# Reordering one batch of attention: late scores ahead of the turned outputs and heads, middle halves together

**Profiler page.** One profiled execution on the slowest core, in us unless ns is written; L12 is line 12 of the kernel. 1 busy time (PEld: TensorE's weight loads), 2 busy tenths in 40 slices (PEclk: granted clock), 3 DMA queues, 4 the chain that ended last, 5 costly groups with the idle time before them and its releaser, 6 DMA issues.

```text
span 249.6 us, 11299 instructions
## 1 busy us (share of the span) xinstructions
PE 227.4 (91%) x4477; PEld 120.0 (48%) x4478; DVE 209.8 (84%) x799; ACT 216.6 (87%) x316; POOL 49.8 (20%) x95
## 2 busy tenths in 40 slices
PE   7559989999999999999999999898989999998970
PEld 2233555656646556556456465464623222223970
DVE  3899998999999999999999999833634887999992
ACT  2595989999999999999999999898857789886784
POOL 8010120311311113113111231120110000000772
PEclk9797999999999999999999999999999999999995
DMA  4305395183543544515605614471201656570145
GB/s 120 95 1 58 73 145 117 46 129 85 125 109 84 128 99 110 126 49 135 146 27 126 156 34 105 106 89 20 70 0 42 127 122 134 129 168 3 42 127 168
DMA packets 58253, 23.55 MB, mean 94 GB/s; under 512 B 42961, under 2 KB 56177, under 8 KB 58225
## 3 DMA queue, kind: packets, MB, share of 16 engines
q1 hardware_dynamic: 57936, 23.16, 42.6%
q10 hardware_dynamic: 288, 0.02, 0.1%
HBM read 4.96 MB, written 2.10 MB: 28 GB/s over the span
## 4 chain that ended last, share of the span: by engine, by line
PE 76%; DVE 10%; ACT 5%; issue 4%; DMA 2%; POOL 0%; ACTq 0%; DVEq 0%
PE O L661 12%; PE O L648 11%; PE S L780 9%; PE M L431 4%; PE M L696 4%; PE S L529 4%; PE S L519 3%; PE M L682 3%; PE S L574 3%; PE S L550 3%; PE O L668 3%; PE S L821 3%; DMA qk<-parts 2%; PE S L790 2%; ACT h L1049 2%
## 5 line engine op out<-in xcount | busy, mean ns | idle before, releaser
L959 ACT ACTIVATE probs_late<-S 128x1024 f32<-128x1024 f32 x64 | 62.3, 1028 | 6.3 <-PE S L550 4.8
L959 ACT ACTIVATE probs_past<-S 128x1024 f32<-128x1024 f32 x64 | 62.6, 1044 | 0.5 <-PE S L519 0.3
L648 PE MATMUL O<-probs_past,values 128*32 128x512 f32 x256 | 35.2, 619 | 5.5 <-DVE qk L1262 2.7
L1640 POOL TENSOR_TENSOR mixed<-values,own 128x120 f32<-128x120 f32 x32 | 15.8, 514 | 90.8 <-DVE values L1269 90.8
L661 PE MATMUL O<-probs_late,mixed 128*32 128x128 f32 x512 | 26.7, 279 | 0.0
L661 PE MATMUL O<-probs_late,values 128*32 128x128 f32 x512 | 26.0, 273 | 0.0
L1515 DVE SCALAR_TENSOR_TENSOR cY<-coup,ratio,Y 128x256 f32<-128x256 f32 x48 | 21.0, 479 | 4.9 <-ACT coup L1058 4.6
L780 PE MATMUL S<-X,cn_w 128*64 128x512 f32 x96 | 24.2, 607 | 0.0
L431 PE MATMUL M<-w_proj,xT_in 128*32 128x224 f32 x256 | 16.3, 375 | 2.9 <-issue 2.9
L959 ACT ACTIVATE probs_middle<-S 128x1024 f32<-128x1024 f32 x16 | 16.7, 1044 | 0.0
L1049 ACT ACTIVATE h<-S,cn_b 128x1024 f32<-128x1024 f32 x12 | 13.4, 1115 | 2.9 <-PE S L780 2.6
(11 more groups left out here) (174 smaller groups left out, 515.2 us busy)
## 6 DMA issues: line engine op xcount, KB each, us to landing
Y<-X SPq DMA_DIRECT2D x48, 128.0 KB, 2.4
xT_in<-in_xT SPq DMA_DIRECT2D x16, 128.0 KB, 2.5
x_res<-in_x SPq DMA_DIRECT2D x16, 128.0 KB, 2.3
out<-result SPq DMA_DIRECT2D x16, 128.0 KB, 1.9
qk<-parts SPq DMA_TRANSPOSE x16, 4.2
future_in<-in_future SPq DMA_DIRECT2D x1, 176.0 KB, 2.8
w_o<-in_w_o SPq DMA_DIRECT2D x2, 64.0 KB, 2.5
cn_w<-in_cn_w SPq DMA_DIRECT2D x2, 64.0 KB, 3.2
```

Of the source, the lines that this page charges most:

```text
L648: mm = pe.matmul(O[32 * g:32 * g + 32, :], values[p][:, 0, g, s, at:at + 32], probs_past[:, s, g, :], start=m == 0, stop=False)
L959: act.activation(dst, S[TILE_BUFFER[n]][:, :, :], ACT.Exp).then_inc(exp_done[n], 1)
L1640: last = pool.tensor_tensor(mixed[p][:, :, :, :, at:at + OUTROW].rearrange("p k g s d -> p k (g s) d"), values[p][:, t, :, :, PAD:PAD + OU ...
```

**Starting point.**

| what | value |
|---|---|
| time, median of 3 runs | 251.57 us (251.42 to 251.74) |
| profiled execution | 251.43 us, span 249.6 us |
| TensorE (PE) busy | 227.4 us, 91% |
| ScalarE (ACT) busy | 216.6 us, 87% |
| VectorE (DVE) busy | 209.8 us, 84% |
| GpSimd (POOL) busy | 49.8 us, 20% |
| chain that ended last | PE 76%, DVE 10%, ACT 5%, issue 4%, DMA 2% |

**Computes.**

```python
q, k, v = heads of x @ Wq.T, x @ Wk.T, x @ Wv.T       # 16 query heads, 4 key heads, 8 wide
v = v * sigmoid(heads of x @ Wg.T)
q, k = rotary(rms_norm(q)) * q_gain, rotary(rms_norm(k))
for half in (0, 1):                                   # the two halves of a head, 4 wide each
    s = einsum('bhqd,bhkd->bhqk', q_half, k_half) / sqrt(4), causal mask
    a_half = softmax(s) @ v_half
y = concat([a1 - lam * a2, a1 + lam * a2])
x = layernorm(x + y @ Wo.T)
x = layernorm(x + ffn(x))
```

**Patch.** In TensorE's `attend` the first late pair of scores moves ahead of the turned outputs, the second late pair ahead of the turned heads, and the second middle half directly behind the first, ahead of the output projection and the turned x1. ScalarE takes the exponential of tile 6 ahead of the copy of the heads. VectorE takes the sum of squares, the normalization of x1, the added epsilon and the first step of the root ahead of the two steps that wait for the turned outputs.

```diff
@@ TensorE, attend @@
                 weigh(b, p, 0)
+                late_pair(b, p, 4)
                 if not first:
                     turn_outputs(b - 1, project_more)
-                late_pair(b, p, 4)
                 weigh(b, p, 1)
+                late_pair(b, p, 6)
                 if not first:
                     turn_heads(b - 1)
-                late_pair(b, p, 6)
                 middle_half(b, p, 8, 0)
+                middle_half(b, p, 8, 1)
                 if not first:
                     output_projection(b - 1)
                     if not second:
                         turn_x1(b - 2)
-                middle_half(b, p, 8, 1)
                 weigh(b, p, 2)
@@ ScalarE, attend @@
                 exponentials(b, 5)
+                exponentials(b, 6)
                 if not first:
                     copy_heads(b - 1)
-                exponentials(b, 6)
                 exponentials(b, 7)
@@ VectorE, attend @@
                     turn_by_sines(b + 2, p)
+                if project_more:
+                    sum_squares(b + 2)
+                if not first and not second:
+                    normalize(b - 2)
+                if project_more:
+                    add_eps(b + 2)
                 if not first:
                     invert_sums(b - 1)
                 if project_more:
-                    sum_squares(b + 2)
+                    root_step(b + 2, 1)
                 if not first:
                     scale_heads(b - 1)
-                if project_more:
-                    add_eps(b + 2)
-                if not first and not second:
-                    normalize(b - 2)
-                if project_more:
-                    root_step(b + 2, 1)
                 if not last:
                     gate_values(b + 1, 1 - p)
```

**Forecast.** The prediction took three full engines, TensorE, ScalarE and VectorE, to bound the attention batches. A 0.7 us delay over 15 batches made 10 us, less 1 for overlapping waits: 260.5 us, range 254.5 to 263.5, slower at 0.82.

**Outcome.** New time over old: 1.0382, so slower.

The changed kernel takes 261.24 us (median, 260.95 to 262.08) against 251.71 us: ratio 1.0382, 95% interval 1.0363 to 1.0402. The span grows from 249.6 to 259.4 us.

A forecast was written before the change was run, and what follows sets the result against it.

The forecast's parts named there:

- Three engines are full, so new waits of TensorE lengthen the batch: Attention batches: of 20 us TensorE is busy 19.92, ScalarE 19.75, VectorE 19.43; any new wait in TensorE's stream lengthens the batch.
- The first late scores can't start before the third past exponential is done, and TensorE idles 0.25 us: Behind the first weighing: late scores wait for a buffer until about 110.8, gaining some 0.35 us; TensorE idles 0.25 us.
- Second late scores, exponential, copy, projection: Path to the third weighing: output projection moves from 114.34 to about 115.4, third weighing starts near 116.2, 0.7 us late.
- The middle halves wait for each other in that gap: TensorE, before the delayed output projection: the middle halves, one behind the other, wait for each other; no separate size given.
- 15 batches at 0.7 us, 10 us, less 1 for overlap: Whole kernel: the third weighing's 0.7 us delay over 15 batches costs 10 us, less 1 for overlapping waits.
- The strongest way to the other side: ScalarE's 6.3 us idle before the late exponentials disappears without a new wait, giving 249 us; faster had chance 0.12.

**Why the prediction was right.**

It forecast 260.5 us (254.5 to 263.5), slower; measured are 261.24 us, 3.8% more than before (95% interval 3.6 to 4.0%).

The main cause: in every batch TensorE waits 0.35 us for ScalarE's copy of the turned heads, which the change puts behind an exponential of 1.02 us. With only that copy put back ahead of the exponential the wait was gone and the kernel took 256.16 us, 1.8% above the kernel before: a bit more than half of the loss, 2.0 of 3.8 points or 5.1 us, hangs on it.

With the copy alone put back, TensorE still waited 0.33 us in each batch ahead of the first late scores (tiles 4 and 5), for a past exponential whose bank they overwrite, and a batch took 10.32 us where it had taken 9.92. The remaining 1.8 points were divided with two more kernels. With the first late pair put back as well it stayed at 1.8%, since a wait of 0.20 us for another exponential then stood ahead of the second late scores (tiles 6 and 7). With the two halves of the middle tile (tile 8) together as the only change, 0.8% was left (interval 0.5 to 1.0%, 253.86 us). What lies between these two kernels, about 1.0 point, belongs to the second late pair ahead of the turned heads and VectorE's order. VectorE's order alone, put back in the changed kernel, moved nothing that shows (260.98 us), which points to the late pair. So does that wait of 0.20 us: it is missing in the kernel with the middle halves alone, where a batch is 0.21 us shorter (10.06 after 10.27 us), and in the kernel that has it the chain of work that ended last (99 to 114 us) runs through TensorE and that exponential, and not through VectorE. The second late pair wasn't run by itself. The shares go by the order in which parts were undone, since they interact: the second middle half put back alone made the changed kernel slower, 266.18 us, because it had filled the wait for the heads.

Point by point:

- *Three engines are full, so new waits of TensorE lengthen the batch.* Right. TensorE is busy 9.91 us in a batch of the changed kernel and was 9.88 us; the batch went from 9.92 to 10.70 us, and TensorE's idle time in it from 0.04 to 0.79 us.
- *The first late scores can't start before the third past exponential is done, and TensorE idles 0.25 us.* The wait is there, 0.33 us, and it is part of the loss: it uses up most of the 0.4 us that the turned heads free ahead of the second late scores, so these come hardly earlier, as the prediction counts it. What it doesn't say is that undoing this step gives nearly nothing: with the first late pair put back the wait was gone and the time was 261.02 us. The second late pair then came before the exponential whose bank it overwrites and waited 0.2 us for it, and the projection waited for the heads as before.
- *Second late scores, exponential, copy, projection: the projection comes 1.06 us later, the third weighing 0.7 us.* Right in its links, and a little short in its sizes. Counted from the batch's first scores, the second late scores start at 6.59 us (107.57 less 100.98; before 6.64), the projection at 8.86 (before 7.73), 1.13 us late, and the third weighing at 9.69 (before 8.91), 0.78 us late. From the second late scores to their exponential the prediction gives the scores 0.7 us but places the exponential 0.9 us on; measured are 0.82 us. It counts the path as a whole and doesn't say that the copy's place is about half of the loss.
- *The middle halves wait for each other in that gap.* Right: the weight loading of the second waits 0.29 us, but in front of a projection that has to wait anyway. Alone in the kernel before, the halves together cost 0.14 us a batch.
- *15 batches at 0.7 us, 10 us, less 1 for overlap.* The total of 9 us is close to the 9.5 to 9.8 us measured, by two errors against each other, so in part by luck: a batch costs 0.79 us, not 0.7, and fewer batches pay it. No run shows the 1 us taken off for waits that overlap. The third batch's copy of the projections comes at 39.48 us, 0.46 us earlier than before; eleven batches later, at 157.25 instead of 149.02 us, it is 8.2 us late (11 times 0.79, less 0.46); the rest of the span adds 1.6 us.
- *The strongest way to the other side: the idle time ahead of the late exponentials, 6.3 us, disappears.* It grew to 7.6 us.

The Trainium skill, in "Perfetto Trace Analysis", section "Optimization Strategy", advises to find the gaps of the engine that one optimizes for and says that a gap which repeats can mean that there isn't enough SBUF or PSUM for the next tile. The wait of 0.33 us for the bank that the third past exponential still reads is such a gap, and the trace agrees that it repeats in each batch. With the first late pair put back it gave way to one of 0.20 us, again for a bank that an exponential still reads; no run shows what more buffers would give.

**What to carry to other kernels.**

Where one engine's stream is full, count a reordering by the path of a whole round (scores, exponential, copy, projection, next scores), not by the start of the piece that is moved forward: the first late scores came 0.19 us earlier in the batch, and the projection and the third weighing came later. A short step on which another engine waits, here a copy of 0.38 us, should not stand behind a long one that nothing waits for as soon. And when an edit removes a wait, look where the engine waits next: here 0.33 us came back as 0.20 us at the next scores, and the time stayed.

**What the runs showed that was not expected.**

Putting the first late pair back took away a wait of 0.33 us of the fullest engine in each batch, and with the copy in either place a batch became only 0.05 to 0.06 us shorter (10.71 to 10.65 and 10.32 to 10.27 us), and the time didn't change by an amount that shows. Of the difference, 0.20 us is the wait at the second late scores that came in its place. The rest, some 0.07 us, shows as TensorE's busy time, which grew in a batch from 9.92 to 9.99 and from 9.89 to 9.96 us; why it grew is not shown.

ScalarE idle for 0.61 us ahead of the copy in each batch, on the other hand, went along with a gain of 5.1 us. In the changed kernel it idled longer, at other places: 0.30 us for late scores and 0.58 us for past ones. The exponentials behind the copy follow one another at about 0.92 us and still met TensorE's next scores in time.
